# Gates and Gram matrix in one pass over the blocks

### What does this kernel compute?

```python
# layer 2: a gate per pixel, times one vector per image, added to x
s = relu(wq_c . q + wk_c . k)                        # one number per pixel; q, k are linear in x
out = (Wexp @ (s / n * sum_of_v)) + bexp + x         # so x += s[pixel] * mixed[channel]
# layer 3: channels are grouped by the cosine between them
nrm = norm(x_flat, axis=2); x_n = x_flat / max(nrm, 1e-12)
cos = einsum('bcn,bdn->cd', x_n, x_n) / B
_, idx = top_k(-abs(cos).T, 8)                       # 8 channels that are least alike
gs  = s  + s[:, idx[:, 1:]].sum(-1)                  # s, sq: sum and sum of squares per channel
gsq = sq + sq[:, idx[:, 1:]].sum(-1)
x_hat = (x - gs/N) * rsqrt(gsq/N - (gs/N)**2 + eps); return gamma * x_hat + beta
```

### What does the change do?

The two stages are merged. Block 0 is gated first; then, for each block n, PE computes the gate product of block n + 1 and turns and multiplies the four chunks of block n, while DVE puts the two gating instructions of block n + 1 between the copies of those chunks. The sums, the norms and their inverses are taken per image, so ACT's square root runs twice; image 0 is completed and turned while image 1 is under way. The operations on the data are the same ones.

```diff
@@ -800,14 +800,15 @@
                                     act.wait_ge(sq3_ready, (n - 1) * KT + k)
                                 act.activation(junk[:, :], X[:, b, k, i * TB:(i + 1) * TB], ACT.Square,
                                                accum_out=sums3[:, 1, b, k, i:i + 1]).then_inc(sq3_ready, 1)
+                            if i == NTB - 1:
+                                act.wait_ge(norm3_ready, b + 1)
+                                act.activation(st3[:, 0, :, b], tot3[:, :, 1, b], ACT.Sqrt).then_inc(nrm3_ready, 1)
 
                 def layer23():
                     act.wait_ge(affine1_ready, 2)
                     for b in range(B):
                         mlp(b)
                     gates()
-                    act.wait_ge(norm3_ready, 1)
-                    act.activation(st3[:, 0, :, :], tot3[:, :, 1, :], ACT.Sqrt).then_inc(nrm3_ready, 1)
                     act.wait_ge(var3_ready, 1)
                     sqrt_of(st3[:, 3, :, :], st3[:, 2, :, :], 0).then_inc(sd3_ready, 1)
                     act.wait_ge(affine3_ready, 1)
@@ -1321,52 +1322,77 @@
                                                  ALU.mult)
                     link1(last)
 
-                def apply_gates(b):
-                    for i in range(NTB):
-                        n = b * NTB + i
-                        dve.wait_ge(s_relu_ready, n + 1)
-                        for k in range(KT):
-                            xx = X[:, b, k, i * TB:(i + 1) * TB]
-                            dve.scalar_tensor_tensor(xx, s_relu[:, n % 2, :], mixed[:, b, k:k + 1], xx, ALU.mult, ALU.add,
-                                                     accum_out=sums3[:, 0, b, k, i:i + 1]).then_inc(x3_ready, 1)
-
-                def evacuate_turned(b):
-                    for c in range(HW // P):
-                        n = b * (HW // P) + c
-                        dve.wait_ge(turned3, n + 1)
-                        dve.tensor_copy(xt[:, n % 4, :], bank[2 + n % 2][:, 0:C]).then_inc(xt_ready, 1)
+                def gate_block(n, k):
+                    b, i = n // NTB, n % NTB
+                    xx = X[:, b, k, i * TB:(i + 1) * TB]
+                    dve.wait_ge(s_relu_ready, n + 1)
+                    dve.scalar_tensor_tensor(xx, s_relu[:, n % 2, :], mixed[:, b, k:k + 1], xx, ALU.mult, ALU.add,
+                                             accum_out=sums3[:, 0, b, k, i:i + 1]).then_inc(x3_ready, 1)
+
+                def evacuate_turned(n):
+                    dve.wait_ge(turned3, n + 1)
+                    dve.tensor_copy(xt[:, n % 4, :], bank[2 + n % 2][:, 0:C]).then_inc(xt_ready, 1)
+
+                def image_sums(b):
+                    dve.wait_ge(x3_ready, (b + 1) * NTB * KT)
+                    dve.wait_ge(sq3_ready, (b + 1) * NTB * KT)
+                    for q in range(2):
+                        last = dve.tensor_reduce(tot3[:, :, q, b], sums3[:, q, b, :, :], AX.X, ALU.add)
+                    last.then_inc(norm3_ready, 1)
+
+                def copy_corner(b):
+                    dve.wait_ge(gram_ready, b + 1)
+                    dve.tensor_copy(gram_01[:, :], bank[4][:, P:C]).then_inc(gram_copied, 1)
+
+                def inverse_norm(b):
+                    dve.wait_ge(nrm3_ready, b + 1)
+                    link1(dve.tensor_scalar(st3[:, 1, :, b], st3[:, 0, :, b], 1e-12, None, ALU.max))
+                    link1(dve.reciprocal(st3[:, 0, :, b], st3[:, 1, :, b]))
+
+                def scale_gram(b):
+                    dve.wait_ge(gram_whole, b + 1)
+                    for m in range(KT):
+                        last = dve.tensor_scalar(gram_s[:, m, :], bank[4 + m][:, 0:C], st3[:, 0, m, b:b + 1], None,
+                                                 ALU.mult)
+                    last.then_inc(gram_scaled, 1)
+
+                def add_cos(b):
+                    dve.wait_ge(gram_turned, b + 1)
+                    for m in range(KT):
+                        if b == 0:
+                            last = dve.tensor_scalar(cos[:, m, :], bank[6 + m][:, 0:C], st3[:, 0, m, b:b + 1], None,
+                                                     ALU.mult)
+                        else:
+                            last = dve.scalar_tensor_tensor(cos[:, m, :], bank[6 + m][:, 0:C], st3[:, 0, m, b:b + 1],
+                                                            cos[:, m, :], ALU.mult, ALU.add)
+                    last.then_inc(cos_added, 1)
+                    dve.wait_ge(cos_added, b + 1)
+
+                def gates_and_gram():
+                    for k in range(KT):
+                        gate_block(0, k)
+                    for n in range(B * NTB):
+                        b, more = n // NTB, n + 1 < B * NTB
+                        for c in range(SUBS):
+                            evacuate_turned(n * SUBS + c)
+                            if c == 1:
+                                if more:
+                                    gate_block(n + 1, 0)
+                                else:
+                                    image_sums(b)
+                            if c == 2 and n == NTB:
+                                add_cos(0)
+                        if more and n % NTB == NTB - 1:
+                            image_sums(b)
+                        if more:
+                            gate_block(n + 1, 1)
+                        if n % NTB == NTB - 1:
+                            copy_corner(b)
+                            inverse_norm(b)
+                            scale_gram(b)
+                    add_cos(B - 1)
 
                 def layer3():
-                    dve.wait_ge(x3_ready, B * NTB * KT)
-                    dve.wait_ge(sq3_ready, B * NTB * KT)
-                    for q in range(2):
-                        for b in range(B):
-                            last = dve.tensor_reduce(tot3[:, :, q, b], sums3[:, q, b, :, :], AX.X, ALU.add)
-                    last.then_inc(norm3_ready, 1)
-                    dve.wait_ge(nrm3_ready, 1)
-                    link1(dve.tensor_scalar(st3[:, 1, :, :], st3[:, 0, :, :], 1e-12, None, ALU.max))
-                    link1(dve.reciprocal(st3[:, 0, :, :], st3[:, 1, :, :]))
-
-                    for b in range(B):
-                        evacuate_turned(b)
-                        dve.wait_ge(gram_ready, b + 1)
-                        dve.tensor_copy(gram_01[:, :], bank[4][:, P:C]).then_inc(gram_copied, 1)
-                        dve.wait_ge(gram_whole, b + 1)
-                        for m in range(KT):
-                            last = dve.tensor_scalar(gram_s[:, m, :], bank[4 + m][:, 0:C], st3[:, 0, m, b:b + 1], None,
-                                                     ALU.mult)
-                        last.then_inc(gram_scaled, 1)
-                        dve.wait_ge(gram_turned, b + 1)
-                        for m in range(KT):
-                            if b == 0:
-                                last = dve.tensor_scalar(cos[:, m, :], bank[6 + m][:, 0:C], st3[:, 0, m, b:b + 1], None,
-                                                         ALU.mult)
-                            else:
-                                last = dve.scalar_tensor_tensor(cos[:, m, :], bank[6 + m][:, 0:C], st3[:, 0, m, b:b + 1],
-                                                                cos[:, m, :], ALU.mult, ALU.add)
-                        last.then_inc(cos_added, 1)
-                        dve.wait_ge(cos_added, b + 1)
-
                     for m in range(KT):
                         last = dve.tensor_scalar(gram_s[:, m, :], cos[:, m, :], 1.0 / B, None, ALU.mult)
                     link1(last)
@@ -1428,8 +1454,7 @@
                     mlp(b)
                 dve.wait_ge(mlp_added, B * NTB * KT)
                 mixing()
-                for b in range(B):
-                    apply_gates(b)
+                gates_and_gram()
                 layer3()
 
             attention_layer()
@@ -1843,6 +1868,8 @@
                 def turn(n):
 
                     b, c = n // (HW // P), n % (HW // P)
+                    if n % SUBS == 0:
+                        pe.wait_ge(x3_ready, (n // SUBS + 1) * KT)
                     if n >= 2:
                         pe.wait_ge(xt_ready, n - 1)
                     for k in range(KT):
@@ -1859,26 +1886,41 @@
                     if c == HW // P - 1:
                         last.then_inc(gram_ready, 1)
 
+                def complete_gram(b):
+                    pe.wait_ge(gram_copied, b + 1)
+                    pe.transpose(bank[5][:, 0:P], gram_01[:, :], ident[:, :]).then_inc(gram_whole, 1)
+
+                def turn_gram(b):
+                    pe.wait_ge(gram_scaled, b + 1)
+                    if b > 0:
+                        pe.wait_ge(cos_added, b)
+                    for m in range(KT):
+                        for k in range(KT):
+                            last = pe.transpose(bank[6 + m][:, k * P:(k + 1) * P], gram_s[:, k, m * P:(m + 1) * P],
```

(48 more changed lines are left out.)

### What does the profiler show before the change?

How to read it: one execution, slowest core, us unless ns; L and a number is a source line. 1 busy time by engine, 2 the same in 40 slices (tenths; PEclk the granted TensorE clock), 3 DMA queues, 4 the chain that set the end, 5 groups by cost and what they waited for, 6 DMA issues and landing times.

```text
span 3058.4 us, 65921 instructions
## 1 busy us (share of the span) xinstructions
PE 2921.1 (96%) x27966; PEld 1604.5 (52%) x27966; DVE 2202.3 (72%) x2692; ACT 1606.1 (53%) x2743; POOL 1790.3 (59%) x845
## 2 busy tenths in 40 slices
PE   5999999999999999999999999999999989999994
PEld 3455555565555555555555555555555553555454
DVE  5788888868778888588888886888777555324554
ACT  3566666656666666366666665666555513131241
POOL 3777777757677777377777776777777720000000
PEclk9999999999999999999999999999999999999997
DMA  3000000000000000000000000000000011000002
GB/s 124 1 1 1 1 1 1 1 1 1 1 1 1 1 1 1 1 1 1 1 1 1 1 1 1 1 1 1 17 12 3 1 20 25 2 2 13 0 1 110
DMA packets 6643, 28.04 MB, mean 9 GB/s; under 512 B 864, under 2 KB 2272, under 8 KB 4320
## 3 DMA queue, kind: packets, MB, share of 16 engines
q1 hardware_dynamic: 6368, 24.00, 2.5%
HBM read 15.61 MB, written 8.39 MB: 8 GB/s over the span
## 4 chain that ended last, share of the span: by engine, by line
PE 93%; DVE 3%; issue 1%; ACT 1%; DMA 0%; POOL 0%; SPq 0%; ACTq 0%; POOLq 0%; DVEq 0%
PE pvo L1590 31%; PE st L1580 29%; PE mx L1559 9%; PE misc L1547 3%; PE mx L1693 3%; PE mx L1857 1%; PE st L1693 1%; PE mx L1818 1%; PE st L1712 1%; PE mx L1712 1%; PE st L1609 1%; DVE arena L940 1%; PE st L1780 1%; PE misc L1600 1%; PE mx L1609 1%
## 5 line engine op out<-in xcount | busy, mean ns | idle before, releaser
L682 ACT ACTIVATE arena<-st 128x512 f32<-128x512 f32 x2048 | 1214.2, 596 | 866.4 <-PE st L1580 847.9
L600 POOL TENSOR_TENSOR arena<-arena 128x1024 f32<-128x1024 f32 x640 | 1511.9, 2362 | 84.9 <-ACT arena L682 39.7
L940 DVE TENSOR_REDUCE arena<-mx 128x1 f32<-128x1024 f32 x1024 | 1200.2, 1214 | 303.0 <-PE mx L1559 294.0
L1590 PE MATMUL pvo<-arena 128*64 128x256 f32 x8192 | 1286.4, 385 | 1.5 <-ACT arena L682 1.4
L1580 PE MATMUL st<-arena 128*64 128x512 bf16 x8192 | 1276.5, 380 | 4.9 <-ACT arena L682 4.1
L1590 PEld LDWEIGHTS pvo<-arena 128*64 128x64 f32 x8192 | 598.5, 137 | 416.7 <-issue 132.9
L1580 PEld LDWEIGHTS st<-arena 128*64 128x64 bf16 x8192 | 508.5, 110 | 357.6 <-issue 34.8
L596 POOL TENSOR_TENSOR arena<-arena 128x1024 f32<-128x1024 f32 x64 | 151.0, 2359 | 584.2 <-ACT arena L682 584.2
L1559 PE MATMUL mx<-arena 64*64 64x512 bf16 x4096 | 323.8, 390 | 12.8 <-DVE arena L940 12.8
L618 POOL IOTA arena<- 128x256 f32 x1 | 0.3, 344 | 364.7 <-DVE X L1258 364.7
L1559 PEld LDWEIGHTS mx<-arena 64*64 64x64 bf16 x4096 | 74.9, 105 | 224.4 <-issue 132.7
(11 more groups left out here) (268 smaller groups left out, 1994.2 us busy)
## 6 DMA issues: line engine op xcount, KB each, us to landing
X<-in_x SPq DMA_DIRECT2D x8, 1024.0 KB, 12.7
out<-X SPq DMA_DIRECT2D x8, 1024.0 KB, 9.2
arena<-in_rel_table SPq DMA_DIRECT2D x8, 364.5 KB, 5.5
arena<-in_w_qkv_t SPq DMA_DIRECT2D x1, 768.0 KB, 11.9
arena<-in_w_t SPq DMA_DIRECT2D x2, 288.0 KB, 3.5
arena<-in_w_t SPq DMA_DIRECT2D x1, 384.0 KB, 3.2
arena<-in_w_t SPq DMA_DIRECT2D x2, 192.0 KB, 3.1
arena<-in_w_proj_t SPq DMA_DIRECT2D x1, 256.0 KB, 12.1
```

The lines of the kernel that those rows point to most:

```text
L600: pool.tensor_tensor(acc_pool[:, :, :], acc_pool[:, :, :], prob[:, j % NBUF, :, :], ALU.add).then_inc(pool_sums, 1)
L682: act.activation(prob[:, j % NBUF, c % 2, :], st[:, c % 2, :], ACT.Exp, scale=SCALE0).then_inc(exp_done, 1)
L940: dve.tensor_reduce(part_max[:, u % SUBS, u // SUBS:u // SUBS + 1], mx[u % 2][:, :, :].rearrange("p r n -> p (r n)"), AX.X, ALU.max).then_ ...
L1590: last = pe.matmul(pvo[half * DH:(half + 1) * DH, 0:QB], v_sb[:, c, h * DH:(h + 1) * DH], prob[:, j % NBUF, c % 2, half * QB:(half + 1) * QB],
```

### What were the times without the change?

| | |
|---|---|
| median of 3 runs | 3065.34 us |
| the profiled execution's own time | 3060.17 us |
| its span | 3058.4 us |
| busy share of the span: PE, DVE, ACT, POOL | 96%, 72%, 53%, 59% |
| mean granted clock of PE | 0.986 |

### Faster or slower?

About level: a run takes 0.23% less time than it did.

| | before | after |
|---|---|---|
| median of 20 runs, us | 3065.14 (3059.79 to 3067.44) | 3057.16 (3054.46 to 3059.07) |
| profiled execution: span, us | 3058.4 | 3053.8 |
| from the first gating instruction to the end of the last Gram product, us | 95.58 | 89.87 |
| before that stretch, us | 2920.33 | 2921.33 |
| behind it, us | 42.49 | 42.60 |

The ratio is 0.9977, with a 95% interval of 0.9970 to 0.9984: faster by 4.9 to 9.2 us. In the two profiled executions the stretch that the change rewrites is 5.7 us shorter, the tail is 0.1 us longer, and the untouched layers ahead took 1.0 us more in the second one, which is why the spans differ by 4.6 us only.

A forecast was written before the change was run, and what follows sets the result against it. PE was taken to bound the merged stage: 1.5 us gating, 4.3 block 0, 76.3 for 14 blocks, 3.5 block 15, about 2 completing image 0, 87.6 instead of 95.6; 8 us less gives 3057.5 us, between 3053 and 3064.5.

The forecast's parts named there:

- PE sets the pace: Merged stage: PE carries gate products (1.72 us a block) and chunks, 5.21 us; with a late Gram product 5.45 us a block.
- the very place that was named: The next block's first gating stands between two DVE copies, so one Gram product comes about 0.2 us late.
- The rival in which 1.5 us of gating stood open in each block: DVE's gatings and copies don't hide under PE: 17.6 us more over 14 blocks, 3075 us; slower by over 0.2%: 0.11.
- PE never idles for long, so I expect full clock throughout: Merged stage: PE has no long pause, so its clock was expected to stay full throughout.
- the 4.3 that were put down without rows of their own: Start of the merged stage: block 0 was put at 4.3 us, after 1.5 us until it is gated.
- 87.6 was forecast: First gating instruction to end of last Gram product: 87.6 us instead of 95.6.
- Completing image 0 under way: Between the blocks of the merged stage: completing image 0 was put at about 2 us.
- The last block: End of the merged stage: block 15 was put at 3.5 us.
- the inverse norms of the second image: Tail behind the merged stage: image 1's inverse norms fit under PE's corner transpose, so the tail stays the same.

### Why the prediction came out as it did

**The main cause.** Before the change the kernel gated all 16 blocks first, at ACT's pace of 2.00 us a block, and PE formed the Gram matrix only then. Merged, ACT's work lies under PE's, and that overlap is the main cause of the gain: with the rest of the change kept and only the overlap undone, the stretch from the first gating to the last Gram product took 94.4 us instead of 89.9, so 4.6 of the 5.7 us went with it. That ACT is hidden was tested by giving ACT a second square for every one: in the kernel before the stretch grew by 21.8 us (95.6 to 117.4), in the merged one by 2.0 us (89.9 to 91.8), with the block unchanged at 5.42 us. The Trainium skill, Perfetto Trace Analysis, section Optimization Strategy, says that where a kernel's most contended engine changes over time, interleaving the regimes may pay. Here it did, by 5.7 us of 95.6.

**Why 32 us of a stage leave only 5.7.** The 16 x 2.00 us of ACT did not vanish. While ACT set the pace, PE had 14 gate products done underneath for nothing; now they stand in PE's own line, 14 x 1.715 = 24.0 us. With 1.5 us for gating block 0, 25.5 us take the place of 32.0. The hand-over between the stages (1.6 us), the low clock behind it (2.3 us) and most of the pause between the images (2.2 of 3.6 us) went too, 12.6 us in all. Given back: 14 waits of 0.21 us for the copy behind a gating (3.0 us), block 0, which has no gate product to hide its waits and ran at half clock (3.6 us over its 3.49 us of work), and 0.5 us in block 15. The sum is 12.6 - 7.1 = 5.5 us; the trace has 5.7. The sum is arithmetic on the two traces; the terms for ACT, for PE's gate products and for the clock were tested singly.

**PE sets the pace: held.** The prediction put a block at 5.45 us: 5.21 us of work on PE and 0.24 us for one Gram product that comes late. The trace shows 5.42, with the wait at the very place that was named. With half the gate product left out a block fell to 4.56 us, by the 0.86 us that PE was spared, so DVE was not the limit. The rival in which 1.5 us of gating stood open in each block did not occur: the second gating of a block lies under two Gram products.

**"PE never idles for long, so I expect full clock throughout": this step failed.** After mixing, PE now has nothing to do until block 0 is gated, 1.8 us, while before the gate products of the later blocks ran on. The granted clock fell from 1.00 to 0.79 in the 14 us around it and to 0.50, which is 1.2 of 2.4 GHz, from 2923 to 2928. Block 0 took 7.1 us from its first transpose instead of the 4.3 that were put down without rows of their own. With two unused products in the gap the clock stayed at 1.00, block 0 took 4.6 us and the stretch 87.4 us instead of 89.9; that kernel ran in 0.9970 (0.9959 to 0.9982) of the time before. So with the clock held, as the forecast had it, the stretch comes to 87.4 us, where 87.6 was forecast. Even that is closer than its terms, whose misses cancel: block 0 took 0.3 us and the last block 0.5 us more, the 14 blocks 0.4 us and the completion of image 0 0.6 us less.

**The small terms.** Completing image 0 under way cost 1.4 us, not 2. The last block took 3.97 us, not 3.5, as its first copy has no gate product to hide under. The tail is 42.6 us against 42.5: the inverse norms of the second image do fit under PE (DVE is done with them at 3011.80, PE's corner transpose ends at 3011.91).

**The total.** 3057.5 us were forecast and 3057.16 measured, and that they agree this closely is luck. The forecast took 8.0 us off the stretch (from 3065.3 us that gives 3057.3); the trace shows 5.7, and the two profiled spans differ by 4.6 us. Taken off 3065.3 us these give 3059.6 and 3060.7 us, still inside the stated range. The medians differ by 8.0 us, but the 20 runs of each kernel scatter by 7.7 us before and 4.6 us after, and what made their medians differ by 2.3 us more than the stretch stays open. The measured difference, 4.9 to 9.2 us, holds both 5.7 and 8.0.

**What was ruled out.** Taking sums and norms per image without the overlap gave a stretch of 94.4 us and a ratio of 0.9996 (0.9986 to 1.0006). Keeping PE busy between the two stages of the kernel before gave 95.0 us and 0.9997 (0.9988 to 1.0007). Neither alone explains the gain. Both together were not tried; put together from the traces (31.35 us to the first Gram product, 27.34 us for image 0, 4.42 us across the pause, 27.92 us for image 1) such a kernel would take about 91.0 us at full clock, an estimate. That is 4.6 us below the kernel before, so much of the gain could be had without overlap if the clock held; the merged kernel with its clock held, 87.4 us, is still 3.6 us shorter.

### What carries over to other kernels?

Before merging two stages with different limits, count what the slower engine of the one was hiding: if the other stage's engine had been working underneath for nothing, that work returns in full, and the gain is the difference (here 32.0 against 25.5 us), not the stage. Look at the start of the merged loop as well: its first block has nothing to overlap with, and a pause on PE of 1.8 us ahead of it cost 2.5 us by the clock, which two unused products took away. And a step put ahead of a copy that PE awaits shows in each turn (0.21 us here, 14 times).

### What did the runs show of the hardware?

PE's clock fell after pauses that looked harmless, and not each time. The kernel before passed the pause between its images (4.42 us from one Gram product to the next, with few instructions of PE in it) at a granted clock of 1.00. In the two variants that keep the stages apart, one with the sums per image and one with PE kept busy between the stages, the same pause took 4.50 and 4.42 us, the granted clock of the 4 us from 2987 to 2991 was 0.57 and 0.62, the next chunks followed by 1.4 to 1.9 us instead of 0.87, and image 1 took 1.7 us longer. Each of these is one profiled execution. So where PE had been kept busy and one fall of the clock was gone, another appeared a little later, and most of the 2.3 us gained was given back. The Trainium skill, TensorE: Matmul & The Clock Gate, section What's actually happening, says that the slow clock is PE's default state and that activity releases it; the traces agree in so far as each fall followed a pause of PE, and the clock came back under work. What decided that one pause of 4.4 us let it fall and another did not was not tried.
